# Unread products of TensorE ahead of the first step: 20 of 512 columns and 24 of 128, in place of 26 of 512

## What was changed

`AWAKE` goes from 26 to 20, and 24 products of 128 columns follow, with the same weights, each into one quarter of the same tile `sc_ps[3]`.

```diff
-AWAKE = 26
+AWAKE = 20
+SHORT = 24
...
             for _ in range(AWAKE):
                 nc.tensor.matmul(sc_ps[3][:], identb[:], identb[:].unsqueeze(1).to_broadcast([P, HC, P]),
                                  start=True, stop=True)
+            for n in range(SHORT):
+                nc.tensor.matmul(sc_ps[3][:, n % HC], identb[:], identb[:], start=True, stop=True)
             pe.wait_ge(dve_const, 6)
```

## The computation

```python
# layer 0, on h = relu(layernorm(x))
A = einsum('od,bdn->bon', adj, h)
C = einsum('od,bdn->bon', adj, h) + b[None, :, None]
pre = A[:, :, None, :] + (C - A)[:, :, :, None]
x = x + max(relu(pre), axis=-1)
# layer 1, on h = relu(layernorm(x)); 8 heads of 32
q, k, v = split(h @ w_qkv)
attn = where(adj == 0, -inf, (q @ k.T) * 32 ** -0.5)
o = softmax(attn) @ v
o = o @ w_proj + b_proj
x = x + o + layernorm(o) * gamma + beta
```

## The kernel as it stood

| | before |
|---|---|
| time, median of 2 runs | 796.5 us (794.77 to 798.23) |
| time of the profiled execution | 796.52 us |
| its span | 794.6 us |
| mean granted TensorE clock | 0.975 of full speed |
| TensorE products, busy | 720.7 us (91%) |
| TensorE weight loads, busy | 491.1 us (62%) |
| VectorE busy | 613.7 us (77%) |
| ScalarE busy | 506.0 us (64%) |
| GpSimd busy | 399.4 us (50%) |

### Profiler output for the unedited kernel

One profiled execution on the slowest core, in us unless ns is written; L12 is line 12 of the kernel. 1 busy time (PEld: TensorE's weight loads), 2 busy tenths in 40 slices (PEclk: granted clock), 3 DMA queues, 4 the chain that ended last, 5 costly groups with the idle time before them and its releaser, 6 DMA issues.

```text
span 794.6 us, 37342 instructions
## 1 busy us (share of the span) xinstructions
PE 720.7 (91%) x16133; PEld 491.1 (62%) x16133; DVE 613.7 (77%) x1482; ACT 506.0 (64%) x1159; POOL 399.4 (50%) x723
## 2 busy tenths in 40 slices
PE   6899999999899988998898899988899998999972
PEld 2467666666576665666665566655666656666651
DVE  4668888888788877887877778877768777787756
ACT  4467777777676667776566665666656676666551
POOL 5315655555555554554554545544445545454336
PEclk9899999999999999999999999999999999999995
DMA  7433545555344455444444433445444453423222
GB/s 182 107 83 82 109 83 109 108 110 108 66 98 94 97 82 108 96 95 83 86 104 83 89 75 87 104 82 95 89 85 86 82 108 82 83 58 54 30 29 53
DMA packets 102819, 70.49 MB, mean 89 GB/s; under 512 B 68368, under 2 KB 101904, under 8 KB 102160
## 3 DMA queue, kind: packets, MB, share of 16 engines
q1 hardware_dynamic: 86288, 51.85, 26.4%
q0 software_dynamic: 16368, 16.25, 15.6%
HBM read 34.54 MB, written 33.03 MB: 85 GB/s over the span
## 4 chain that ended last, share of the span: by engine, by line
PE 86%; issue 6%; DVE 3%; DMA 2%; ACT 1%; POOL 1%; SPq 1%; DVEq 0%; POOLq 0%; ACTq 0%
PE a_ps L346 21%; PE sum_ps L468 11%; PE a_ps L358 10%; PE pv_ps L438 8%; PE sum_ps L441 7%; PE sc_ps L417 7%; PE sc_ps L389 6%; PE sc_ps L367 6%; PE a_ps L328 5%; PE pv_ps L453 2%; PE sc_ps L421 2%; DMA x_sb<-in_x 1%; DVE smax L692 1%; DMA out<-y_sb 1%; ACT p_sb L572 1%
## 5 line engine op out<-in xcount | busy, mean ns | idle before, releaser
L572 ACT ACTIVATE p_sb<-sc_ps 128x512 f32<-128x512 f32 x256 | 142.7, 602 | 72.4 <-PE sc_ps L421 72.4
L692 DVE TENSOR_REDUCE smax<-sc_ps 128x4 f32<-128x512 f32 x256 | 158.5, 682 | 7.4 <-PE sc_ps L389 7.3
L872 POOL TENSOR_TENSOR oT_lo<-oT,oT_hi 128x256 f16<-128x256 f32 x128 | 84.7, 673 | 136.8 <-ACT oT_hi L585 136.8
L346 PE MATMUL a_ps<-hT,w_hi 128*128 128x512 f16 x512 | 136.9, 391 | 4.9 <-DVE qk_lo L680 2.6
L680 DVE TENSOR_TENSOR qk_lo<-a_ps,qk_hi 128x512 f16<-128x512 f32 x128 | 86.3, 674 | 27.5 <-ACT qk_hi L559 25.8
L438 PE MATMUL pv_ps<-p_sb,v_sb 128*32 128x128 f32 x2048 | 105.3, 275 | 0.5 <-DVE oT L725 0.4
L441 PE MATMUL sum_ps<-p_sb,sel_sum 128*32 128x128 f32 x2048 | 104.5, 273 | 0.0
L725 DVE TENSOR_TENSOR oT<-pv_ps,pv_sb 128x512 f32<-128x512 f32 x64 | 44.3, 692 | 77.7 <-PE pv_ps L453 77.7
L866 POOL TENSOR_TENSOR h_parts<-h_sb,h_parts 128x256 f16<-128x256 f32 x128 | 84.5, 678 | 34.3 <-ACT h_parts L535 33.1
L565 ACT ACTIVATE cpart<-sc_ps,max_flag 128x128 f16<-128x128 f32 x32 | 11.7, 367 | 115.5 <-PE sc_ps L395 115.5
L527 ACT ACTIVATE h_sb<-x_sb,shift,rstd 128x256 f32<-128x256 f32 x128 | 78.3, 614 | 7.8 <-POOL shift L859 7.8
(11 more groups left out here) (112 smaller groups left out, 1787.8 us busy)
## 6 DMA issues: line engine op xcount, KB each, us to landing
x_sb<-in_x SPq DMA_DIRECT2D x32, 512.0 KB, 3.7
out<-in_x SPq DMA_DIRECT2D x31, 512.0 KB, 3.7
out<-y_sb POOLq DMA_DIRECT2D x31, 512.0 KB, 6.1
w_sb<-in_L_gnn_w_qkv SPq DMA_DIRECT2D x1, 768.0 KB, 6.9
hT<-h_parts SPq DMA_TRANSPOSE x33, 4.5
out<-y_sb SPq DMA_DIRECT2D x2, 256.0 KB, 2.1
wp_sb<-in_L_gnn_w_proj SPq DMA_DIRECT2D x1, 256.0 KB, 6.5
gamma_sb<-in_L_gnn_ln_gamma SPq DMA_DIRECT2D x1, 128.0 KB, 6.1
```

What stands on the lines that cost most here:

```text
L346: mm = nc.tensor.matmul(a_ps[c % 2][:].rearrange("p (b n) -> p b n", b=G), w[:, dc, col:col + P], hT[:, par, part, :, dc], start=(k == 0), ...
L572: nc.scalar.activation(p_sb[:, j, i], sc_ps[i][:], ACT.Exp, scale=SCALE).then_inc(p_ready, 1)
L692: nc.vector.tensor_reduce(smax[:, i, 0, j], sc_ps[i][:], AX.X, ALU.max).then_inc(smax_ready, 1)
L872: nc.gpsimd.tensor_tensor(oT_lo[:, b], oT[:, b], oT_hi[:, b], ALU.subtract).then_inc(olo_ready, 1)
```

## Timing with the edit

New time over old: 0.9292, so faster.

| | before | after |
|---|---|---|
| time, median | 797.66 us (789.25 to 800.92, 10 runs) | 739.58 us (738.48 to 741.07, 11 runs) |
| profiled execution, time | 796.52 us | 740.29 us |
| its span | 794.6 us | 738.4 us |
| instructions in the trace | 37342 | 37378 |

The ratio is 0.9292, 95% interval 0.926 to 0.9324. The prediction was 796.5 us, 794.0 to 799.0, with 0.01 for a gain of over 2%. A run is compared with the kernel before of the same series. The scatter of the kernel before belongs to that disturbance, so its medians are over all its runs.

A forecast was written before the change was run, and what follows sets the result against it. The prediction took the first wanted product to be bound by the transfer into hT, then qk_lo by VectorE and GpSimd. With 1.3 us out and 1.4 us in ahead of a wait, the sum was zero: 796.5 us, range 794.0 to 799.0.

The forecast's parts named there:

- On the path that sets the end the sum is zero: Before the first step: 1.3 us of wide products out, 1.4 us of narrow in, ahead of a 2.25 us wait; no change.
- The strongest way to a slower time: After 24.01 us: narrow products lower the clock earlier, slow stretch some 2 us longer, 798.5 us; over 2% slower had 0.01.
- at most 1.5 us: Clock kept high from 24.01 us on: six products in about 1.3 us, not 2.65; at most 1.5 us gained with the scores.
- Narrow products follow at 0.06 us: Unread products at the start: 128-column products follow at about 0.06 us, so 24 take 1.4 us.
- The end of the series sets nothing: Start: unread products end near 14.8 us, still 2.1 us ahead of the transfer into hT that releases the first wanted product.
- Faster first projections: From 16.96 us: with the clock up, products finish some 1.7 us sooner, but the gain becomes idle time until qk_lo at 23.26.

## Review

### Why the prediction was wrong

**The main cause.** TensorE ran out of instructions in the kernel before, and the change stopped that by adding 36 instructions ahead of the steps. The instructions of TensorE come to it in packets of 16 KB, blocks of 256, one block ahead of the one that it executes. A step has 1024 of them, so the edges of the blocks stand at the same products in every step, and 36 instructions more (18 products, 18 weight loads) shift them all. With the old unread products kept whole and 18 products of 8 columns put into idle time at the start of TensorE's program, the kernel took 738.7 us, against 777.2 us without them in the same series; the changed kernel took 739.6 us. With the narrow products but the old number of instructions it took 776.1 us. With 18 products put in only at step 16, at 369 us, TensorE in the profiled execution idled 11.5 us of 172 before that point and 0.0 us of 328 after it, and the kernel took 754.4 us, again beside 777.2 us.

**Where the 56 us lay.** The spans differ by 56.2 us. In the kernel before, TensorE paused 36 times at a block edge, 48.2 us in all, in groups that have no wait in the program; the profile puts 43.0 us of idle time down to "issue" there, less than 48.2, since it draws the last product before a pause into the pause. The granted clock fell to half three times for 3.4 us in the middle of that run (a mean of 0.96 in the stretches 440 to 480, 560 to 600 and 640 to 680 us), each time 0.1 to 1.0 us after a pause had ended; at half pace that costs some 1.7 us each, an estimate. The rest, about 3 us, is not accounted for. The changed kernel has no such pause and no such fall.

**How the pauses come about.** This chain is read from the times of the packets; of its steps the part of the copy was tried. In the kernel before, one edge stood in the projection of v (L358) just as the transposes into hT, a DMA of each step, ended, and the block behind it takes only 3.8 us to execute (198.73 to 202.51 us). As long as its successor's transfer began 0.25 us after the crossing (the moment at which TensorE passed the edge), it landed 2.7 us ahead of need. At 198.73 us it began 1.2 us after, and landed 1.4 us ahead. After so tight a landing the next transfer in this kernel began about 3.5 us after the crossing in place of 0.7 us (44 of 45 cases over 2.8 us), and there it stood behind the copy of x to out, which ran until 208.04 us: it began 5.5 us after the crossing, and TensorE was dry for 2.0 us and, one block later, for 0.9 us. In the changed kernel the edge comes 2 us earlier, its block takes 5.5 us, and though the transfer waits for the transposes (2.3 us) it lands 2.2 us ahead. That the copy belongs to the cause was tried: issued some 3.4 us earlier, with TensorE's program as before, it brought the old kernel from 786.3 to 750.5 us, and the changed kernel from 739.6 to 738.7 us, nothing.

**The step that failed** was "On the path that sets the end the sum is zero". The prediction took out six products of 512 columns (1.3 us), put in 24 of 128 (1.4 us), both ahead of a wait of 2.25 us for the first transposed h, and concluded that nothing changes. It counted the change by columns and by clock, as time at the place where it stands, and left out that 26 products had become 44: a term of the sum was missing, not mis-sized, and it was worth -56 us. The page of the kernel before could have warned of it:

```profile
PE 86%; issue 6%; DVE 3%; DMA 2%; ACT 1%; POOL 1%; SPq 1%; DVEq 0%; POOLq 0%; ACTq 0%
...
L417 PE MATMUL sc_ps<-qk_lo,qk_hi 32*128 32x128 f16 x1024 | 59.6, 216 | 14.0 <-issue 14.0
...
L417 PE MATMUL sc_ps<-qk_hi 32*128 32x128 f16 x1024 | 59.8, 219 | 8.4 <-issue 8.4
```

"issue" is 6% of the chain that ended last, some 48 us, and two product groups of the transposed scores, which wait for nothing inside the group, had 14.0 and 8.4 us of idle time put down to it. The rows on which the prediction rests end at 61.5 us, and it took the steps behind them for undisturbed.

**"The strongest way to a slower time"** was, in the prediction, a clock that falls earlier because the narrow products keep TensorE less active. It did not: the clock was up for the first projections (four in 1.02 us in place of 1.58), though the pause ahead of them had grown from 2.25 to 3.06 us. The shape isn't shown to be the reason, for with the 26 wide products untouched two other executions had 1.02 us too, and with the narrow ones and the copy moved one had 1.72 us. Nor does it matter: the kernels with 18 products at the start and with the changed start and the copy moved had the clock up for the next group (four in 1.02 us, not 1.87), and were 0.8 and 0.9 us faster than the changed kernel, in other series; the prediction had allowed at most 1.5 us for that.

**What held.** Narrow products follow at 0.06 us (24 in 1.50 us; forecast 1.4). The end of the series sets nothing: it ended at 13.8 us (forecast 14.8; full pace set in at 8.3 us, in the kernel before at 10.5 us), the first projection began at 16.86, released by the transfer into hT as before. Faster first projections turned into idle time until VectorE's qk_lo was done (4.28 us in place of 2.61), and the next group ran again at half pace (1.87 us for four).

**The range** of 5 us lay closely round the two runs of before that were known (794.8 and 798.2 us). Ten runs went from 789.3 to 800.9 us, and two later series gave medians of 777 and 786 us, while the runs of each kernel without pauses stayed within 3.2 us. Such a scatter is itself a sign of a disturbance that comes and goes.

**What stays open.** Why the transfer at the edge at L358 first lost a microsecond at 198.73 us and not in an earlier step; why a tight landing is followed by a late transfer in the kernel before (44 of 45), but in 7 of 17 cases only with the copy moved and in neither of two in the changed kernel; and what the other places of the edges are worth: with 148 instructions more the kernel took 743.9 us where I had expected 797 or more, since a late transfer does no harm ahead of a block that takes 7 us.

### What to carry to other kernels

In an unrolled program on an engine that is always busy, idle time put down to "issue" in the middle of a group without waits, at places 256 instructions apart, was missing instructions here: list the packets of the instruction queue beside the places where the engine crosses the edges, and look for the block that executes fastest (here 3.8 us, where the others took 5 to 7) and for large packets near it. Any edit that changes the number of instructions of such an engine ahead of a periodic loop may move the time by several per cent for that reason alone, so compare it with a control that has the old work and the new number of instructions. Here 36 instructions of padding took 38 us off and an earlier transfer with large packets 36 us; both want to be measured anew after every edit.

### What the runs showed of the hardware that I had not expected

- TensorE's instruction blocks are fetched one ahead; TensorE resumed 1.4 us after a missing block had landed (median of 36 pauses in the kernel before, 1.2 to 1.7 us).
- After a block that landed less than 1.5 us ahead of need, the next transfer began a median of 3.6 us after the crossing in the kernel before (45 cases) and of 3.1 us with 148 instructions more (15 cases), against 0.7 and 1.2 us after margins over 1.75 us. With the copy moved this was so in 7 of 17 cases, in the changed kernel in neither of two.
- A packet of 16 KB on the instruction queue mostly took 0.9 to 1.5 us. It began as the transposes into hT ended (199.12 us, 2.3 us after the crossing, in the changed kernel) or as the copy packets of 32 KB ended, which take 1.6 us each (208.04 us in the kernel before, 204.29 us with the copy moved).
- 18 products of 128 x 128 weights by 8 columns took 0.64 us together at the start of the program, 0.035 us each, and 0.59 us at 369 us.
